# Gating the mixed spectrum and adding residual rows by accumulating DMAs in a spectral language-model block

## What was changed

In the chunk stage the gate multiplies the mixed spectrum on its way out of PSUM (VectorE, `apply_gate`), in place of ScalarE's copy. For this the spectrum lies with both chunks of a 128-token tile in 32-row lanes, real part in partitions 0 to 63 and imaginary part in 64 to 127, tile by tile along the columns; unused lanes are zeroed once. The gate is spread in the same layout. The mixing has eight products per batch of 64 stationary columns (before, four of 116), and the inverse is one product of 512 columns per batch (before, four of 256). ScalarE writes the inverse's result to z (`keep`), and GpSimd issues a DMA that adds the residual rows, straight from the gathered tile, to z in SBUF. The gathered rows have eight slots, the index copies are gone, and all loops of this stage are unrolled.

```diff
-        rows = [st.sb(f"rows{i}", [P, 2, 2 * D]) for i in range(4)]
+        RING, LANE = 8, 32
+        rows = [st.sb(f"rows{i}", [P, 2, 2 * D]) for i in range(RING)]
...
-            def z_add(s, c):
-                pool.wait_ge(summed, done(s))
-                pool.sem_inc(k.pool_waited, 1)
-                nc.gpsimd.tensor_tensor(k.z[:, bass.ds(s * 2 * D, 2 * D)], k.z[:, bass.ds(s * 2 * D, 2 * D)],
-                                        total[c % 4][:, :], ALU.add).then_inc(z_done, 1)
...
+            def gather(s):
+                if s >= BATCHES:
+                    return
+                if s >= RING:
+                    pool.wait_ge(residual_added[s % RING], 16 * (s // RING))
+                    pool.sem_inc(k.pool_waited, 1)
+                for t in range(2):
+                    nc.gpsimd.indirect_dma_start(rows[s % RING][:, t, :], None, k.table[:, :],
+                                                 bass.IndirectOffsetOnAxis(ap=k.idx[:, s * 2 + t:s * 2 + t + 1], axis=0),
+                                                 bounds_check=CODES - 1).then_inc(rows_gathered[s % RING], 16)
+
+            def residual(s):
+                pool.wait_ge(z_done, s + 1)
+                pool.sem_inc(k.pool_waited, 1)
+                pool.dma_start(k.z[:, s * 2 * D:(s + 1) * 2 * D].rearrange("p (t n) -> p t n", t=2),
+                               rows[s % RING][:, :, D:2 * D], accum_op=ALU.add).then_inc(residual_added[s % RING], 16)
+
+            for s in range(RING):
+                gather(s)
+            for s in range(BATCHES):
+                residual(s)
+                if s > 0:
+                    gather(s + RING - 1)
+            for s in range(RING):
+                pool.wait_ge(residual_added[s], 16 * (BATCHES // RING))
...
-                for r in range(2):
+                for t in range(2):
                     for c in range(DH):
-                        mm = nc.tensor.matmul(mix_ps[0:4 * HIGH, u, r * D:(r + 1) * D], act_in[pair_par][:, c, r, u, :],
-                                              pw[:, r, c, :], start=c == 0, stop=c == DH - 1)
+                        for r in range(2):
+                            mm = nc.tensor.matmul(mix_ps[r * 64:(r + 1) * 64, u, t * D:(t + 1) * D],
+                                                  act_in[pair % 2][:, c, r, u * 2 + t, :, :].rearrange("p a l -> p (a l)"),
+                                                  pw[:, r, c, :], start=c == 0, stop=c == DH - 1)
                 mm.then_inc(mixed, 1)
...
+            def inverse(s):
+                if s < 0:
+                    return
+                pe.wait_ge(gated, s + 1)
+                need(pe, z_done, s - 2)
+                nc.tensor.matmul(back_ps[:, s % 2, :], k.idft_high[:, :], mix[s % 2][:, :], start=True, stop=True
+                                 ).then_inc(back_mm, 1)
...
+            for pair in range(PAIRS):
+                s = 2 * pair
+                spectrum(s + 4)
+                mixing(s)
+                spectrum(s + 5)
+                inverse(s - 1)
+                gate_up(pair + 1)
+                mixing(s + 1)
+                gate_turn(s + 2)
+                inverse(s)
+                gate_turn(s + 3)
+            inverse(BATCHES - 1)
...
-                nc.scalar.activation(k.z[:, bass.ds(s * 2 * D, 2 * D)].rearrange("p (t n) -> p t n", t=2),
-                                     rows[slot][:, :, D:2 * D], ACT.Copy).then_inc(kept, 1)
...
-            def mix_copy(s, u):
-                act.wait_ge(mixed, done(s))
-                act.wait_ge(back_mm, done(s - 2))
-                nc.scalar.activation(mix[u][:, :, :].rearrange("p r n -> p (r n)"), mix_ps[0:4 * HIGH, u, :],
-                                     ACT.Copy).then_inc(mixed_copied, 1)
...
+            def keep(s):
+                if s < 0:
+                    return
+                act.wait_ge(back_mm, s + 1)
+                nc.scalar.activation(k.z[:, s * 2 * D:(s + 1) * 2 * D], back_ps[:, s % 2, :], ACT.Copy).then_inc(z_done, 1)
...
+            for pair in range(PAIRS):
+                s = 2 * pair
+                unpack(s + 4)
+                unpack(s + 5)
+                tap0(pair + 2)
+                gate_fn(pair + 1)
+                keep(s - 1)
+                gate_copy(s + 2)
+                gelu(pair + 1)
+                gate_copy(s + 3)
+                keep(s)
+            keep(BATCHES - 1)
...
-                nc.vector.scalar_tensor_tensor(out=total[slot][:, :], in0=gate[slot][:, :], scalar=1.0,
-                                               in1=back_ps[:, slot % 2, :], op0=ALU.add, op1=ALU.mult).then_inc(summed, 1)
...
+            def apply_gate(s):
+                dve.wait_ge(mixed, s + 1)
+                dve.wait_ge(gate_copied, s + 1)
+                need(dve, back_mm, s - 2)
+                nc.vector.scalar_tensor_tensor(out=mix[s % 2][:, :], in0=gate[s % 4][:, :], scalar=1.0,
+                                               in1=mix_ps[:, s % 2, :], op0=ALU.add, op1=ALU.mult).then_inc(gated, 1)
...
+            convolve(0, [0] * 4, range(1, TAPS))
+            for pair in range(PAIRS):
+                marks = [0] * 4
+                convolve(pair + 1, marks, (1, 2, 3))
+                apply_gate(2 * pair)
+                convolve(pair + 1, marks, (4, 5, 6))
+                apply_gate(2 * pair + 1)
```

More of the change, by code:

```diff
@@ L108, in shape_constants @@
     inv = [(re * weight).T, (im * weight).T]
-    rows = 4 * HIGH
-    idft_high = np.zeros((rows, 2, 2, P))
+    idft_high = np.zeros((P, P))
     for r in range(2):
[L112 to L116, removed]
+        for c in range(2):
+            at = r * 64 + c * 32
+            idft_high[at:at + HIGH, c * CHUNK:(c + 1) * CHUNK] = 0.5 * inv[r][LOW:]
     idft_low = np.zeros((P, 8, P))
@@ L138, in shape_constants @@
                          1).astype(np.float16)
-    return f32, idft_high.reshape(rows, -1).astype(np.float32), f16
+    return f32, idft_high.astype(np.float32), f16
 def build(nc, d, out, sizes):
@@ L157, in build @@
         k.const = sb("const", [P, sizes["c_f32"]])
-        k.idft_high = sb("idft_high", [4 * HIGH, 2, 2, P])
+        k.idft_high = sb("idft_high", [P, P])
         k.c16 = sb("c16", [P, sizes["c_f16"]], F16)
@@ L454, in stage_b @@
     with Stage(nc, "b") as st:
[L455 to L461, removed]
+        pads_zeroed = st.sems("pads_zeroed")[0]
+        rows_gathered = st.sems(" ".join(f"rows_gathered{i}" for i in range(8)))
+        residual_added = st.sems(" ".join(f"residual_added{i}" for i in range(8)))
+        stages = st.sems("dft_done gate_mm gate_turned mixed back_mm low_copied high_copied first_tap gate_ready gate_copied "
+                         "gelu_done conv_done gated z_done")
+        (dft_done, gate_mm, gate_turned, mixed, back_mm, low_copied, high_copied, first_tap, gate_ready, gate_copied,
+         gelu_done, conv_done, gated, z_done) = stages
         pw, gate_w, dw = k.pw, k.gate_w, k.dw
-        rows = [st.sb(f"rows{i}", [P, 2, 2 * D]) for i in range(4)]
-        tile_idx = [st.sb(f"tile_idx{i}", [P, 2], I32) for i in range(4)]
+        RING, LANE = 8, 32
+        rows = [st.sb(f"rows{i}", [P, 2, 2 * D]) for i in range(RING)]
         high = [st.sb(f"high{i}", [P, DH, 2, 2, 4, PAD + HIGH]) for i in range(2)]
         conv = [st.sb(f"conv{i}", [P, DH, 2, 8, HIGH]) for i in range(2)]
-        act_in = [st.sb(f"gelu{i}", [P, DH, 2, 2, 4 * HIGH]) for i in range(2)]
-        mix = [st.sb(f"mix{i}", [4 * HIGH, 2, D]) for i in range(2)]
-        spread = st.sb("spread", [P, DH * 8, CHUNK])
+        act_in = [st.sb(f"gelu{i}", [P, DH, 2, 4, 2, LANE]) for i in range(2)]
+        mix = [st.sb(f"mix{i}", [P, 2 * D]) for i in range(2)]
+        spread = st.sb("spread", [P, DH * 4, 2, 2, LANE])
         gate = [st.sb(f"gate{i}", [P, 2 * D]) for i in range(4)]
-        total = [st.sb(f"total{i}", [P, 2 * D]) for i in range(4)]
         spec_ps = st.banks("spec", 2)
@@ L476, in stage_b, with need @@
         BATCHES, PAIRS = B, B // 2
+        def need(eng, sem, step):
+            if step >= 0:
+                eng.wait_ge(sem, step + 1)
         @block.sync
         def _(sp):
[L480 to L484, removed]
+            sp.wait_ge(dft_done, 8)
             for w, name in ((k.q_w, "q_T"), (k.k_w, "k_T"), (k.v_w, "v_T"), (k.o_w, "o_T")):
@@ L489, in _ @@
         def _(pool):
-            def gather(s, slot):
-                nc.gpsimd.tensor_copy(tile_idx[slot][:, :], k.idx[:, bass.ds(s * 2, 2)]).then_inc(idx_ready, 1)
-                pool.wait_ge(idx_ready, s + 1)
-                pool.sem_inc(k.pool_waited, 1)
[L494 to L497, removed]
@@ L528, in _, with spectrum @@
+            for s in range(RING):
+                pool.wait_ge(residual_added[s], 16 * (BATCHES // RING))
         @block.tensor
         def _(pe):
[L530 to L534, removed]
+            def spectrum(s):
+                if s >= BATCHES:
+                    return
```

(203 more changed lines are left out.)

14 lines of the change are left out of this document (1 added, 13 removed).

## The program it belongs to

```python
h = _L0_tok_ref(x, codebook, W1, b1, W2, b2)              # 32 batches of 256 tokens, 256 wide
h = h + _L0_attn_ref(_layernorm(h), ...)
h = h + _L0_ffn_ref(_layernorm(h), ...)

# inside _L0_attn_ref, for chunks of 64 tokens
Xh = jnp.fft.rfft(chunks, axis=2)                         # 33 bins
X_low, X_high = Xh[:, :, :4, :], Xh[:, :, 4:, :]
...
H_r = _causal_conv(X_high.real, dw_r, pw_r)               # 7 taps over bins, GELU, 256x256 product
H_i = _causal_conv(X_high.imag, dw_i, pw_i)
g = sigmoid(chunks.mean(axis=2) @ gate_w.T)[:, :, None, :]
A_high = lax.complex(H_r * g, H_i * g) + X_high
...
Y = jnp.fft.irfft(concatenate([A_low_fused, A_high], axis=2), n=64, axis=2)
```

## Baseline

| what | before |
|---|---|
| time, median of 3 runs | 1214.74 us (1212.8 to 1216.04) |
| profiled execution, its own time | 1218.1 us |
| profiled execution, span | 1216.2 us |
| mean granted TensorE clock | 0.888 |
| busy over the span: PE / PEld / DVE / ACT / POOL | 942.0 / 784.6 / 723.2 / 522.7 / 569.5 us |
| chunk stage, from its first index copy to its last add | 117.9 to 345.5 us |
| busy from 170 to 190 us, in the middle of that stage: PE / DVE / ACT / POOL | 18.39 / 20.00 / 15.30 / 13.79 us |

### Its profile

How to read it: one execution, slowest core, us unless ns; L and a number is a source line. 1 busy time by engine, 2 the same in 40 slices (tenths; PEclk the granted TensorE clock), 3 DMA queues, 4 the chain that set the end, 5 groups by cost and what they waited for, 6 DMA issues and landing times. The chain is left out here.

```text
span 1216.2 us, 19253 instructions
## 1 busy us (share of the span) xinstructions
PE 942.0 (77%) x5248; PEld 784.6 (65%) x5248; DVE 723.2 (59%) x2302; ACT 522.7 (43%) x1261; POOL 569.5 (47%) x533
## 2 busy tenths in 40 slices
PE   5996689999869999599999995675767675676661
PEld 4986577777657888378888884454545454555451
DVE  6775569999907777558888886533333333333300
ACT  4122457666515655257767663232322222223220
POOL 2221867767210000112222221577777877787774
PEclk9998589999979999879999998788887879888886
DMA  6011263333010000002222223577777777777763
GB/s 208 36 52 55 84 206 89 86 87 87 8 30 1 0 0 1 9 1 102 96 79 78 78 94 131 133 140 147 150 142 141 152 141 152 141 155 140 152 129 39
DMA packets 66191, 113.99 MB, mean 94 GB/s; under 512 B 8244, under 2 KB 45620, under 8 KB 66152
## 3 DMA queue, kind: packets, MB, share of 16 engines
q0 software_dynamic: 29776, 55.07, 25.4%
q1 hardware_dynamic: 36376, 58.47, 14.6%
HBM read 73.27 MB, written 40.24 MB: 93 GB/s over the span
## 5 line engine op out<-in xcount | busy, mean ns | idle before, releaser
L1565 POOL DMA_INDIRECT out_rows<-e_y,e_si x128 | 204.4, 1597 | 66.1 <-issue 46.8
L719 DVE SCALAR_TENSOR_TENSOR b_conv<-b_high,bw_dw,b_conv 128x232 f32<-128x232 f32 x384 | 173.3, 524 | 15.7 <-ACT b_conv L637 15.7
L1551 POOL DMA_INDIRECT e_x<-token_rows,e_gi x128 | 138.2, 1080 | 50.0 <-issue 38.8
L1616 PE MATMUL e_ps_x<-const,e_x 128*128 128x128 f32 x256 | 50.9, 332 | 135.6 <-DMA e_x<-token_rows,e_gi 135.5
L1616 PEld LDWEIGHTS e_ps_x<-const,e_x 128*128 128x128 f32 x256 | 33.8, 165 | 158.7 <-DMA e_x<-token_rows,e_gi 128.6
L1675 ACT ACTIVATE e_xT<-e_ps_x 128x512 f32<-128x512 f32 x64 | 38.2, 597 | 194.5 <-PE e_ps_x L1616 194.5
L495 POOL DMA_INDIRECT b_rows<-code_table,b_tile_idx x64 | 87.8, 1372 | 38.0 <-POOL b_tile_idx L491 27.1
L1773 DVE TENSOR_TENSOR e_hidden<-e_ps_up,e_gate 128x256 f32<-128x256 f32 x64 | 27.2, 425 | 130.0 <-PE e_ps_up L1627 79.2
L1636 PE MATMUL e_ps_down<-e_w,e_hidden 128*128 128x256 f32 x256 | 97.3, 517 | 3.5 <-DVE e_hidden L1773 3.0
L1691 ACT ACTIVATE e_y<-e_ps_down,e_wcol 128x256 f32<-128x256 f32 x128 | 53.7, 471 | 100.1 <-DMA out_rows<-e_y,e_si 65.1
L1627 PE MATMUL e_ps_gate<-e_xT,e_w 128*128 128x256 f32 x256 | 84.4, 462 | 0.7 <-ACT e_xT L1675 0.7
(11 more groups left out here) (194 smaller groups left out, 2389.6 us busy)
## 6 DMA issues: line engine op xcount, KB each, us to landing
e_w<-in_experts SPq DMA_DIRECT2D x64, 384.0 KB, 3.8
token_rows<-d_x SPq DMA_DIRECT2D x16, 648.0 KB, 3.5
out_rows<-d_res SPq DMA_DIRECT2D x16, 512.0 KB, 4.2
code_table<-z SPq DMA_DIRECT2D x16, 256.0 KB, 2.0
z<-in_codes_T SPq DMA_DIRECT2D x4, 512.0 KB, 7.5
e_x<-token_rows,e_gi POOLq DMA_INDIRECT x128, 4.2
out_rows<-e_y,e_si POOLq DMA_INDIRECT x128
z<-in_tok_W SPq DMA_DIRECT2D x4, 256.0 KB, 5.3
```

The source lines that it names most:

```text
L719: ins = nc.vector.scalar_tensor_tensor(out=acc, in0=high[par][:, c, r, :, :, tap:tap + HIGH].rearrange("p u q l -> p (u q) l"), scalar=dw[ ...
L1551: nc.gpsimd.indirect_dma_start(x[slot][:, hf, :], None, k.token_rows[:, :], bass.IndirectOffsetOnAxis(ap=gi[slot][:, hf:hf + 1], axis=0), ...
L1565: nc.gpsimd.indirect_dma_start(out[:, :], bass.IndirectOffsetOnAxis(ap=si[c % ROUND][:, hf:hf + 1], axis=0), y[par][:, hf, :], None, bound ...
L1616: mm = nc.tensor.transpose(x_ps[par][:, h * CAP + hf * P:h * CAP + (hf + 1) * P], x[slot][:, hf, h * P:(h + 1) * P], k.ident)
```

## Timing with the edit

New time over old: 1.0703, so slower.

The changed kernel takes 1299.38 us (median of 4 runs, 1297.45 to 1303.56) against 1214.76 us before (4 runs): ratio 1.0703, 95% interval 1.0673 to 1.0733, 84.6 us slower. Its profiled execution has a span of 1296.9 us and a mean granted TensorE clock of 0.854 (before 0.888). The loss lies in the chunk stage: the first product of the attention stage behind it starts at 439.08 us, before at 353.05 us, 86.0 us later.

What follows compares the result with a forecast made beforehand. VectorE was taken to bound the chunk stage: 14 steady pairs saving 1.1 to 1.9 us each (15 to 27 us), about 4 us at the start, less 2 us at the tail, net about 25 us: 1190 us, between 1176 and 1208.

Steps and rivals of the forecast that it cites:

- VectorE should stay the limit at 10.2 to 11 us per pair: Chunk stage, steady pairs of batches: VectorE still sets the pace, 10.2 to 11 us per pair against 12.1 before.
- VectorE's own work: Chunk stage, per pair: 24 convolution taps and two sums, 8.95 + 1.27 = 10.2 us.
- a tap stands still under GpSimd's tensor adds: Chunk stage: GpSimd's two adds of 1.3 us stop VectorE's taps, part of 1.9 us per pair that goes.
- Mixing in eight products of 64 columns: Chunk stage, TensorE: twice the products with 64 columns each, so mixing stays at about 2 us per batch.
- The strongest other side: Chunk stage: unbroken taps hold GpSimd's issues, VectorE idles 84 us against 27 gained, about 1270 us; slower given 0.09.
- the earlier start: Chunk stage's beginning: gathers without index copies start 1 to 2 us sooner, perhaps a shorter stall; say 4 us.
- The 2 us for the last accumulating DMA: Chunk stage's tail: the last DMA adding into z costs about 2 us more.

## Afterwards

### Why the prediction was wrong

The kernel became 84.6 us slower because, with eight slots for gathered rows, the gathers and the adds of the residual rows close a dependency cycle of 20.5 us per pair of batches, where the kernel before took 12.1 us. Eleven pairs ran at that pace (178.07 to 403.67 us), which makes 92 us more than before; 86.0 us of them are left at the start of the attention stage. A slot stays taken until the residual rows in it have been added to z, and GpSimd's program issues the gather that refills it behind the next batch's add. That add waits for ScalarE's write of z; in ScalarE's order that write stands behind the unpacking of the batches five and six places further on, and that unpacking waits for rows that are gathered only behind the add of an earlier batch. With 9 slots and nothing else changed a pair took 14.5 us (kernel 1229.4 us), with 11 slots 12.0 us (1190.6 us against 1211.6 us before), and with 8 slots but without the add 10.1 us (1164.2 us).

In the trace of the changed kernel no gather waited for its own slot: from the second on each started 0.3 us behind the issue ahead of it, and GpSimd waited 127.5 us for the writes of z ahead of its adds. So in the steady state the wait is that of the order in GpSimd's program, which the number of slots shifts. Issuing each gather ahead of that add, with eight slots, was not tried; how much of the 20.5 us the order alone is worth stays open.

- "VectorE should stay the limit at 10.2 to 11 us per pair" is the step that failed: the pair took 20.5 us, and VectorE stood idle for 131.7 us waiting for the mixing. It added up what each engine has to do and did not ask how far ahead the gathers may run. The diff had the answer: before, a slot was free as soon as the spectrum and ScalarE's copy of the residual rows had read it; after, the add has to have read it. Before, the add of batch s stood in GpSimd's program ahead of the gather of batch s + 9; after, it stands ahead of that of batch s + 7. The add of an odd batch 2p - 1 is issued in the middle of pair p, the gather issued behind it serves batch 2p + 6, and that batch is the first thing that TensorE wants in pair p + 1. Eight slots sound like twice four, but they leave less than one pair of lead.
- VectorE's own work was sized rightly: 10.2 us per pair was forecast, and 10.1 us per pair was measured where nothing else held it (without the add).
- The forecast that a tap stands still under GpSimd's tensor adds fits: with those adds gone the longest tap is 460 ns, before 1542 ns.
- Mixing in eight products of 64 columns was forecast at 2 us per batch and took 1.95 us in 16 records at the full granted clock; 16 records of 128 columns took 3.72 us in the attention stage before. This agrees with the Trainium skill, "TensorEngine Tiling (Array Packing)", Theoretical Speedup, where a small dimension of at most 64 gives up to twice the speed.
- The strongest other side, unbroken taps that hold GpSimd's issues (1270 us, about 55 us slower), had the right sign, but not the main cause; that it came nearer to the 84.6 us than the forecast is luck. It priced an idle time of 12 us of VectorE in every 48 taps. With 8 slots and two thirds of VectorE's taps left out no gather was held, and a pair still took 17.5 us: the hold is worth 3.0 us of 20.5, inside the cycle. It is smaller than forecast because a gather gets through at every gate product (VectorE's multiplication by the gate, between runs of 12 taps), 5.05 us apart, and not only at the end of 48 taps.
- The hold is what keeps the change from its full gain once there are slots enough. With 11 slots a pair takes 12.0 us and with 12 slots 12.1 us; with 11 slots and two taps of six 9.5 us, at TensorE's limit. GpSimd's three issues per batch, one of them new, do not reliably fit between the moments at which a gather gets through; from 184 to 298 us it never paused for more than 0.31 us. The 1190.6 us with 11 slots equals the forecast of 1190 us only in the total.
- TensorE's idle time adds to the cycle: after 8.35 us without work the spectrum took 2.13 us, at a granted clock of 0.50 (1.2 GHz), and the mixing 3.38 us, at 0.56 on average; 6 us later in the same pair they took 1.17 and 1.95 us at 1.00 (2.4 GHz). That is 2.4 us of the 20.5. Over the steady stretch the granted clock was 0.74 to 0.76, in the kernel before 1.00.
- Of the small terms, the earlier start came out: the first gather was issued 1.6 us sooner, and the longest held one at the start took 11.2 us in place of 14.8 us. The 2 us for the last accumulating DMA had no row behind it; these DMAs took 4.0 us from issue to landing (median).

What stays open: with 11 slots the profiled execution gains 23 us of span, of which the chunk stage accounts for 14 (first attention product at 338.8 instead of 353.0 us). The rest lies in later stages, which the change does not touch, and was not followed up.

### What to carry to other kernels

When a buffer gets a later last reader, work out the lead again: follow the slot from that reader's release through the program order of every engine to the refill, and see which batch the refill serves, and which other batch's work stands ahead of it; if it is wanted before the next release, the whole path becomes the period, and more buffers of the old kind may still be too few. In a profile, three engines that each wait long for the next, with none of them busy, show such a cycle, and one more slot is the cheapest test of it. Work moved from GpSimd's arithmetic into its DMA queue is not free there: count the issues per period, and look how long they last beside the vector work that they will meet.

### What the runs showed of the hardware

- An indirect gather's issue on GpSimd, 1.0 us alone, can last until the end of VectorE's unbroken run of taps, whose two tensor inputs both lie in SBUF: 11.2 us at the start of the stage, up to 4.75 us in steady state. It ends about 1.0 us after the run does, or after the start of a gate product, which reads one input from PSUM. At the start of the stage the first two gathers in the run still passed in 1.2 us each; in steady state the first was often held too (3.84 us).
- The issue of the plain accumulating DMA from the same queue was not held: 1.17 to 1.53 us with 8 slots, at most 1.79 us with 11. The Trainium skill, "SBUF — State Buffer", Who interferes with whom, says that a VectorE instruction with two SBUF inputs contends with a GpSimd instruction that reads SBUF, not with one that only writes it, and that one with at most one SBUF input outside the two-port modes does not contend. The traces agree as far as a gather reads its indices from SBUF and the plain DMA has none; that this is the reason was not tried.
- GpSimd's tensor add did the reverse and stopped VectorE: 1.3 to 1.6 us of add in the kernel before, and a tap of up to 1542 ns; without the adds the longest tap is 460 ns.
